# A gated cross-attention and FFN block: statistics one tile at a time, a table of buffers, and another order of TensorE's matmuls

## Chip, cores and metric

One core of a Trainium2 chip runs the whole program. The metric is the device time of one execution in microseconds; the time before is the median of three executions. The engines are TensorE (PE), VectorE (DVE), ScalarE (ACT), GpSimd (POOL) and SyncE (SP), which here only issues DMAs.

## The reference

```python
x = x + tanh(g_xattn) * xattn(layernorm(x), ctx)     # x 2048 x 256, ctx 1601 x 192
x = x + tanh(g_ffn) * ffn(layernorm(x))

def xattn(x, context):                               # 16 heads of 16
    q, k, v = x @ Wq.T + bq, context @ Wk.T + bk, context @ Wv.T + bv
    attn = softmax(einsum('bihd,bjhd->bhij', q, k) / 4)
    return einsum('bhij,bjhd->bihd', attn, v).reshape(...) @ Wo.T + bo

def ffn(x):                                          # 704 hidden
    xq = fake_quant(x)                               # one scale from max|x|, round, clip to int8
    h = fake_quant(silu(xq @ q(w_gate).T) * (xq @ q(w_up).T))
    return h @ q(w_down).T
```

All in float32. The softmax subtracts each row's maximum over all 1601 keys.

## The kernel before

**Tiling.** The 2048 rows of x are four blocks of 512, the 16 heads four groups of 4: 16 groups (block, heads), numbered n. Keys are 13 tiles of 128 (the last has 65). Each q and k value is kept as a high and a low part, so that a head takes 32 of the 128 partitions; a pair of heads lies in rows 0 to 63 and 64 to 127, and `KS` and `QS` hold k and q in that form. A matmul on one head thus uses one half of TensorE's rows.

**What a group needs.** (1) *Maxima*: scores with the queries in partitions, 26 chunks a group (`CHUNKS`, `NCH`). A chunk is two matmuls of 512 columns, one on each half, into two neighbouring banks (L875), and one VectorE reduction over both (L1153). Chunks 24 and 25 hold the keys left over, four tiles of 66 columns for each half (reduction L1156). VectorE turns the maxima (L1161, L1164), splits them into two parts (L1170, L1172), and SyncE moves them through DRAM into a row of `QS` (`shift`). (2) *Scores*: 52 tiles a group, keys in partitions, 512 queries in columns, one matmul each (L891), tile i on half i % 2, into three banks in turn. ScalarE takes the exponential of each into `probs` (L721), a ring of four buffers of four tiles. (3) *Products* with V, for each key tile four heads side by side in 32 columns each (L902), summed in bank `SCR` over the 13 key tiles. They are cut into quarters of 128 queries: 52 quarters a group. ScalarE copies the finished sum to U (L712, `output_out`) ahead of the exponential of the next group's tile `AHEAD`; the next group's first product waits for `u_ready`. U's row of sums then goes through DRAM to VectorE (`invert_sums`, L1178) and back as R, and GpSimd multiplies (L610).

**The order.** TensorE's program is written out. In group n its maxima belong to groups n+1 and n+2 (`EARLY` = 14 chunks ahead) and its scores are `AHEAD` = 9 tiles ahead of the products. A group is 17 visits: `MAXED[v]` chunks and `SCORED[v]` score tiles, mixed as chunk, two scores, chunk, the rest of the scores (or two scores, chunk, one score where there is one chunk), and then `VISITS[v]` quarters of product (`visit`, `product`). From visit `WHOLE` = 8 of the last but one group on no maxima are left; scores and products then go key tile by key tile. VectorE's order of reductions comes from `PLAN`.

**The front.** `START` lists k, q, v and transposed-x tiles that TensorE makes first, among them, in pairs, group 0's 26 maxima chunks and 14 of group 1 (`PAIRED`); `CLOSING` is the end of it, with the first nine score tiles and v tiles 8 to 12. ScalarE evicts each tile. For most k and q tiles both parts are written into one of `PSLOTS` = 6 slots of the `probs` buffer (L704, L705), GpSimd subtracts (`cut`, L544), SyncE stores them to DRAM (`parts_to_dram`, L406), and the loads of `KS` and `QS` read from there. The j-th such tile uses slot j % 6: the last six are q (0,1), (1,1), (0,2), (1,2), (0,3), (1,3) in slots 0 to 5. Slots 3 and 4 lie in `probs` ring buffer 0, slots 5 and 0 in buffer 1, slots 0, 1 and 2 in buffer 2; so the exponentials in `LAST` first wait for stores (`stored_parts`).

**Statistics of rows 512 to 2047** (for the layernorm). VectorE does `bn_stats` and `bn_aggr` of four row tiles in one block after maxima chunk 7 and of four more after chunk 9, and one reciprocal for all after chunk 12. ScalarE takes the three square roots ahead of v tile 5 and normalises tiles 4 to 7 ahead of k (1,3).

Of the kernel before, what the change touches and what calls it, by code (L numbers as in the profile page):

```python
# [53 lines left out]
PSLOTS = 6  # L54
ROOT_GUESS = 1597463007.0
# [25 lines left out]
AHEAD = 9  # L81
TILE0 = GH * KT
VISITS = [3] * 8 + [4] + [3] * 8
SCORED = [4] + [3] * 16
MAXED = [2] + [2, 1] * 8
# [34 lines left out]
WHOLE = 8  # L120
LATE = AHEAD + TILE0 * (NB * NG - 2) + sum(SCORED[:WHOLE])
# [21 lines left out]
def build(nc, x, ctxT, WqT, WkT, WvT, WoP, bq, bk, bv, bo, wg, wu, wd, g_x, g_f, clip_x, clip_d, out):  # L143
    with ExitStack() as ctx:
# [157 lines left out]
        CLOSING = [[("s", 0), ("s", 1), ("v", 8), ("s", 2)], [("v", 9), ("s", 3), ("s", 4), ("v", 10)], [("s", 5), ("v", 11), ("s", 6), ("s", 7), ("v", 12), ("s", 8)]]  # L302
        LAST = [e for tiles in CLOSING for e in tiles]
        last_v = [e for e in LAST if e[0] == "v"]
        ENDED = len(START) + len(last_v)
        SB = 4
# [7 lines left out]
        stored_by = lambda r, n: 16 * len([i for i in range(r, n, PSLOTS) if i])  # L314
        width = lambda e: KCH[e[2]][1] if e[0] == "k" else QB

        def parts_of(e):

            if e in slot_at:
                return slots[slot_at[e] % PSLOTS][:, :, 0:width(e)]  # L320
            return k_parts[:, :, KCH[e[2]][0]:KCH[e[2]][0] + width(e)]
# [27 lines left out]
        def _(sp):  # L349
# [50 lines left out]
            def parts_to_dram(e):  # L400

                kind, m, c = e
                n0, scr = (KCH[c][0], k_scr) if kind == "k" else (QB * c, q_scr)
                sp.wait_ge(parts_done, part_at[e] - HOST + 1)
                dst = scr.rearrange("s h d n -> (h d) s n")[P * m:P * m + P, :, n0:n0 + width(e)]
                sp.dma_start(dst, parts_of(e)).then_inc(parts_out[slot_at[e] % PSLOTS], 16)  # L406

            def in_dram(e):

                sp.wait_ge(parts_out[slot_at[e] % PSLOTS], stored_by(slot_at[e] % PSLOTS, slot_at[e] + 1))  # L410

# [227 lines left out]
        def _(act):  # L639
# [10 lines left out]
            def later_normalise(n):  # L650
                act.wait_ge(nbias_ready, 1)
# [11 lines left out]
            for i, e in enumerate(START):  # L663
# [4 lines left out]
                if e == ("v", 5, 0):  # L668
                    for n in range(1, 4):
                        sqrt_var(n)  # L670
                if e in (("k", 1, 3), ("q", 0, 1), ("q", 0, 2)):
                    later_normalise(c + 1 if kind == "q" else 1)
# [11 lines left out]
                else:  # L684
# [13 lines left out]
                    if j == PSLOTS:  # L698
# [3 lines left out]
                    if j > PSLOTS:  # L702
                        act.wait_ge(parts_out[j % PSLOTS], stored_by(j % PSLOTS, j))
# [23 lines left out]
            for e in LAST:  # L727
# [70 lines left out]
        def _(pe):  # L798
# [55 lines left out]
            def max_chunk(b, g, c):  # L854
# [3 lines left out]
                if c == 0:  # L858
# [6 lines left out]
                if b == 0 and g < 2 and c == QT:  # L865
                    pe.wait_ge(q_in[g], 48)
                if b == 0 and g < 2 and CHUNKS[c - 1][1] == 0 and r == 1:
                    pe.wait_ge(k_end_in[g], 96)
                pe.wait_ge(mx_reduced, NCH * n + c + 1)
                bank = 4 + 2 * (c % MXR)  # L870
                n0, w = (512 * r, 512) if r < MAIN else (NK - TAIL, TAIL)
                for k, (p, t) in enumerate(tiles):
                    for e in range(2):
                        r0 = HALF * e
                        mm = pe.matmul(PS[:, bank + e, k * w:k * w + w], QR[r0:r0 + HALF, g, p, P * t:P * t + P],  # L875
                                       KR[r0:r0 + HALF, PAIRS * g + p, n0:n0 + w], start=True, stop=True)
                mm.then_inc(mx_scores, 1)
# [107 lines left out]
            def maxima(u):  # L985

                n = u // NCH
                if n < NB * NG:
                    max_chunk(n // NG, n % NG, u % NCH)

            tile, unit, done = AHEAD, NCH + EARLY, 0
            for n in range(NB * NG):
                first = 0
                for v in range(len(VISITS)):
                    if n > NB * NG - 2 or (n == NB * NG - 2 and v >= WHOLE):
                        break
                    for u in range(MAXED[v] - 1):
                        maxima(unit + u)
                    for i in range(tile, min(tile + 2, NB * NG * TILE0)):
                        score_tile(i)  # L1000
                    maxima(unit + MAXED[v] - 1)
                    for i in range(tile + 2, min(tile + SCORED[v], NB * NG * TILE0)):
                        score_tile(i)
                    tile, unit = tile + SCORED[v], unit + MAXED[v]
                    visit(n, first, VISITS[v])
                    first += VISITS[v]
# [68 lines left out]
        def _(dve):  # L1075
# [16 lines left out]

            def inverse_root(n):
# [17 lines left out]
            def later_roots():  # L1111

                dve.wait_ge(std_ready, 4)
                dve.reciprocal(rstd[:, 4:TOK], std[:, 4:TOK]).then_inc(rstd_ready, 1)
                dve.wait_ge(rstd_ready, 2)
                dve.scalar_tensor_tensor(nbias[:, 4:TOK], mv[:, 4:TOK, 0], -1.0, rstd[:, 4:TOK], ALU.mult, ALU.mult).then_inc(nbias_ready, 1)
# [369 lines left out]
```

## Time and profile before

| | us |
|---|---|
| median of 3 executions | 692.84 (691.65 to 693.63) |
| profiled execution, own time | 692.01 |
| its span | 689.8 |
| TensorE matmul busy | 662.9 (96%) |
| VectorE busy | 595.7 (86%) |
| ScalarE busy | 524.4 (76%) |
| GpSimd busy | 114.1 (17%) |
| exponentials, L721, 832 of them | 435.8 |
| reductions, L1153, 384 of them | 449.7 |
| maxima matmuls, L875, 1024 of them | 189.8 |
| score matmuls, L891, 832 of them | 236.2 |
| product matmuls, L902, 3056 of them | 236.0 |

Times of rows count from the start of the span. Busy time of TensorE is that of pipelined matmuls whose ends are modelled. A group of rows that overlap counts once, so the busy time of a line can be less than count times mean. "[x <-A B]" in a timeline row is idle time of the engine ahead of it and what ended it. The front lasts to about 93, the 16 groups from there to 616 (the last U copy), the FFN after that.

### The profile page before, as it was taken

The page shows a single profiled execution, that of the slowest core. Times are in us where ns is not written, and L with a number is a line of the kernel's source. Part 1 is how long each engine was busy: PE and PEld are TensorE (multiplying, and loading weights), DVE is VectorE, ACT ScalarE, POOL GpSimd, SP SyncE. Part 2 cuts the span into 40 slices and gives each one's busy share as a digit, 9 for nine tenths or more (in the row PEclk, how much of TensorE's full clock was granted, in tenths as well). Part 3 has the DMA queues.
Part 4 walks back from the last instruction along what each step waited for, and adds up shares of the span by engine and source line. Part 5 has one row for each costly group of instructions (what it writes and reads, how often), then busy time and mean ns, then how long its engine had stood idle before and what let it go on. Part 6 is the DMA issues. An engine that isn't in the chain of part 4 may idle for free.

```text
span 689.8 us, 13969 instructions
## 1 busy us (share of the span) xinstructions
PE 662.9 (96%) x5609; PEld 323.5 (47%) x5612; DVE 595.7 (86%) x751; ACT 524.4 (76%) x982; POOL 114.1 (17%) x117
## 2 busy tenths in 40 slices
PE   8899699899999999999999999999999999998987
PEld 6454344344444444444444444444444444447474
DVE  6778459999999999999999999999999995688887
ACT  3246458788788888888888888888878887764965
POOL 4614800400000000000000000000000004200845
PEclk9959769999999999999999999999999999999998
DMA  8675600200001010101000100010000001000003
GB/s 210 181 206 188 218 1 3 65 15 26 17 28 29 9 29 17 35 10 36 10 27 11 35 11 27 11 34 12 26 19 2 12 9 54 8 3 1 0 1 123
DMA packets 26994, 30.32 MB, mean 44 GB/s; under 512 B 12001, under 2 KB 18658, under 8 KB 26930
## 3 DMA queue, kind: packets, MB, share of 16 engines
q1 hardware_dynamic: 25330, 26.55, 13.3%
q0 software_dynamic: 560, 2.16, 1.0%
q8 instruction: 44, 0.72, 0.4%
q10 hardware_dynamic: 1040, 0.72, 0.4%
q14 instruction: 20, 0.16, 0.1%
HBM read 17.32 MB, written 7.93 MB: 37 GB/s over the span
## 4 chain that ended last, share of the span: by engine, by line
PE 75%; DVE 11%; ACT 7%; issue 4%; DMA 2%; POOL 0%; ACTq 0%; DVEq 0%; POOLq 0%
PE PS L902 27%; PE PS L891 20%; PE PS L875 16%; DVE mx L1153 5%; ACT probs L721 3%; PE PS L835 2%; PE PS L967 2%; PE PS L802 1%; PE PS L1070 1%; ACT V L771 1%; PE PS L818 1%; PE PS L803 1%; DVE nparts L1170 1%; ACT U L712 1%; DMA q_scr<-probs 1%
## 5 line engine op out<-in xcount | busy, mean ns | idle before, releaser
L721 ACT ACTIVATE probs<-PS 128x512 f32<-128x512 f32 (+1 forms) x832 | 435.8, 601 | 92.0 <-PE PS L891 79.6
L1153 DVE TENSOR_REDUCE mx<-PS 128x2 f32<-128x1024 f32 x384 | 449.7, 1220 | 44.1 <-PE PS L875 34.1
L891 PE MATMUL PS<-QS,KS 64*128 64x512 f32 (+1 forms) x832 | 236.2, 439 | 4.1 <-ACT probs L721 3.3
L902 PE MATMUL PS<-probs,V 128*32 128x384 f32 (+5 forms) x3056 | 236.0, 408 | 0.0
L875 PE MATMUL PS<-KS,QS 64*128 64x512 f32 (+1 forms) x1024 | 189.8, 402 | 5.7 <-DVE mx L1153 4.4
L891 PEld LDWEIGHTS PS<-QS,KS 64*128 64x128 f32 (+1 forms) x832 | 100.7, 183 | 94.0 <-ACT probs L721 75.0
L875 PEld LDWEIGHTS PS<-KS,QS 64*128 64x128 f32 x1024 | 91.1, 189 | 107.3 <-issue 61.6
L902 PEld LDWEIGHTS PS<-probs,V 128*32 128x32 f32 (+1 forms) x3056 | 69.8, 109 | 93.7 <-issue 75.8
L610 POOL TENSOR_TENSOR big<-U,R 128x512 f32<-128x512 f32 x15 | 19.3, 1284 | 422.8 <-DMA R<-r_scr 422.8
L1156 DVE TENSOR_REDUCE mx<-PS 128x8 f32<-128x528 f32 x32 | 21.7, 682 | 13.5 <-PE PS L875 13.5
L846 PE MATMUL PS<-ident 128*128 128x128 f32 x214 | 27.3, 292 | 1.8 <-POOL ident L533 1.8
L846 PEld LDWEIGHTS PS<-ident 128*128 128x128 f32 x214 | 26.8, 207 | 2.6 <-POOL ident L533 1.8
L1056 PE MATMUL PS<-probs,QSf 128*128 128x512 bf16 (+1 forms) x93 | 21.8, 380 | 2.3 <-ACT probs L754 1.3
L626 POOL TENSOR_TENSOR KSf<-V 128x512 f32<-128x512 f32 x15 | 18.8, 1275 | 11.9 <-ACT V L773 11.9
L544 POOL TENSOR_TENSOR probs<-probs 128x512 f32<-128x512 f32 (+2 forms) x11 | 13.0, 1183 | 38.6 <-ACT probs L705 38.5
L1223 DVE SCALAR_TENSOR_TENSOR x_sb<-PS,scal,x_sb 128x512 f32<-128x512 f32 x8 | 5.9, 750 | 14.9 <-PE PS L967 13.3
L1070 PE MATMUL PS<-QSf,big 128*128 128x256 bf16 x96 | 15.4, 295 | 1.9 <-DVE big L1416 1.9
L802 PE MATMUL PS<-big 96*128 96x256 f32 (+1 forms) x26 | 11.9, 549 | 5.4 <-ACT V L658 5.4
L575 POOL TENSOR_SCALAR xn<-xn,winv 128x256 f32<-128x256 f32 (+1 forms) x14 | 7.2, 535 | 58.3 <-DVE winv L1143 58.3
L835 PE MATMUL PS<-big,probs 128*128 128x512 f32 x32 | 15.6, 610 | 1.0 <-ACT big L681 1.0
L771 ACT ACTIVATE V<-PS,winv 128x512 f32<-128x512 f32 (+1 forms) x24 | 16.2, 722 | 0.5 <-PE PS L1056 0.5
L1056 PEld LDWEIGHTS PS<-probs,QSf 128*128 128x128 bf16 (+1 forms) x96 | 8.7, 100 | 14.3 <-issue 3.1
(155 smaller groups left out, 381.9 us busy)
## 6 DMA issues: line engine op xcount, KB each, us to landing
QS<-q_scr SPq DMA_DIRECT2D x42, 128.0 KB
q_scr<-probs SPq DMA_DIRECT2D x7, 512.0 KB, 4.6
KS<-k_scr SPq DMA_DIRECT2D x6, 400.2 KB, 4.4
out<-xn SPq DMA_DIRECT2D x16, 128.0 KB, 1.7
R<-r_scr SPq DMA_DIRECT2D x60, 32.0 KB, 1.8
x_sb<-in_x SPq DMA_DIRECT2D x3, 512.0 KB, 6.5
KS<-probs SPq DMA_DIRECT2D x12, 100.1 KB, 3.0
KS<-probs SPq DMA_DIRECT2D x12, 100.0 KB, 2.4
```

The lines of the kernel that those rows point to most:

```text
L610: pool.tensor_tensor(dst, U[:, n % 2, :], R[:, :], ALU.mult).then_inc(u_free, 1)
L721: act.activation(probs[0:r, (i // GH) % PRING, j, :], PS[0:r, score_bank(i), :], ACT.Exp, scale=SCALE).then_inc(exp_done, 1)
L771: act.activation(silu[0:r, k % 4, :], PS[0:r, 2 * (k % 4), :], ACT.Silu, scale=winv[0:r, 0, i:i + 1]).then_inc(silu_ready, 1)
L835: mm = pe.matmul(dst[:, :], wq_sb[:, a, P * m:P * m + P], xnT[:, a, QB * c:QB * c + QB], start=(a == 0), stop=(a == 1))
L846: pe.matmul(PS[:, bank, 0:P], ident[:, :], ident[:, :], start=True, stop=True)
L875: mm = pe.matmul(PS[:, bank + e, k * w:k * w + w], QR[r0:r0 + HALF, g, p, P * t:P * t + P], KR[r0:r0 + HALF, PAIRS * g + p, n0:n0 + w], st ...
L891: pe.matmul(PS[0:r, score_bank(i), :], KR[r0:r0 + HALF, PAIRS * g + p, P * kt:P * kt + r], QR[r0:r0 + HALF, g, p, :], start=True, stop=Tru ...
L902: mm = pe.matmul(PS[32 * j:32 * j + 32, SCR, P * q0:P * q1], V[0:r, kt, GH * g + j, :], probs[0:r, (KT * n + kt) % PRING, j, P * q0:P * q1 ...
L1056: mm = pe.matmul(PS[0:r, 2 * (k % 4) + w, :], wT[:, w, a, P * i:P * i + r], xqT[:, a, QB * n:QB * n + QB], start=(a == 0), stop=(a == 1))
L1070: mm = pe.matmul(PS[:, t % 6, 0:D], hq[0:r, i, P * t:P * t + P], wdT[0:r, i, :], start=(i == 0), stop=(i == IT - 1))
L1153: dve.tensor_reduce(top[:, p, :, t], PS[:, bank:bank + 2, :], AX.X, ALU.max).then_inc(mx_reduced, 1)
L1156: dve.tensor_reduce(top[:, p, :, :], src, AX.X, ALU.max).then_inc(mx_reduced, 1)
```

## The change

Three edits:

- **Statistics.** Tiles 8 to 15 are done one at a time: `bn_stats` after chunks 6, 8, ..., 20 and `bn_aggr` after 7, 9, ..., 21. The reciprocals are three, after chunks 4, 16 and 24. The square roots move to v tile 0, k (1,3) and q (1,1); the first normalisation to k (1,2).
- **Buffers.** `SLOT` deals the slots: q (0,1), (1,1), (0,2), (1,2), (0,3), (1,3) now use 3, 4, 5, 0, 1, 2. The exponentials wait for slots 3 and 4 before tile 0, for 5 and 0 before tile 4, and for 1 and 2 before tile 8, which is no longer in `CLOSING` (`AHEAD` = 8).
- **Order.** A group is 19 steps of `ORDER`. A step is a list of (score tiles, chunk halves), done in this order, and the quarters of product behind it. A chunk's halves are separate (`max_half`), the first one on the half of TensorE's rows that the matmul before it did not use; the reduction is released by the second.

```diff
+SLOT = [0, 1, 2, 3, 4, 5, 3, 4, 5, 0, 1, 2]
-AHEAD = 9
+AHEAD = 8
-VISITS = [3] * 8 + [4] + [3] * 8
-SCORED = [4] + [3] * 16
-MAXED = [2] + [2, 1] * 8
+ORDER = [
+    ([], 1),
+    ([(2, 2), (1, 0)], 3),
+    ([(0, 2), (3, 2)], 4),
+    ([(1, 1), (1, 1)], 1),
+    ([(1, 1), (1, 1)], 3),
+    ([(0, 2), (3, 2)], 5),
+    ([(0, 2), (3, 2)], 3),
+    ([(2, 2), (1, 0)], 2),
+    ([(1, 2), (2, 2), (1, 0)], 1),
+    ([(0, 2), (2, 0)], 3),
+    ([(2, 2), (1, 1)], 3),
+    ([(0, 1), (2, 1), (1, 1)], 3),
+    ([(2, 2), (1, 0)], 3),
+    ([(0, 2), (3, 2)], 3),
+    ([(1, 2), (2, 0)], 3),
+    ([(1, 1), (1, 2), (1, 0)], 3),
+    ([(1, 2), (2, 1)], 3),
+    ([(2, 2), (1, 0)], 3),
+    ([(1, 2), (2, 2)], 2),
+]
...
-                if e == ("v", 5, 0):
-                    for n in range(1, 4):
-                        sqrt_var(n)
-                if e in (("k", 1, 3), ("q", 0, 1), ("q", 0, 2)):
+                if e in (("v", 0, 0), ("k", 1, 3), ("q", 1, 1)):
+                    sqrt_var((("v", 0, 0), ("k", 1, 3), ("q", 1, 1)).index(e) + 1)
+                if e in (("k", 1, 2), ("q", 0, 1), ("q", 0, 2)):
                     later_normalise(c + 1 if kind == "q" else 1)
...
-                for r in {0: (3, 4), GH: (5, 0), 2 * GH: (1, 2)}.get(e[1], ()):
+                for r in {0: (3, 4), GH: (5, 0)}.get(e[1], ()):
                     stored_parts(r)
                 exp_tile(e[1])
+            for r in range(1, 3):
+                stored_parts(r)
...
                 for k, (p, t) in enumerate(tiles):
-                    for e in range(2):
-                        r0 = HALF * e
-                        mm = pe.matmul(PS[:, bank + e, k * w:k * w + w], ...)
+                    mm = pe.matmul(PS[:, bank, k * w:k * w + w], ...)
+                if end:
+                    mm.then_inc(mx_scores, 1)
...
+                for v, (step, quarters) in enumerate(ORDER):
...
+                    for scores_here, halves in step:
+                        for i in range(tile, tile + scores_here):
+                            score_tile(i)
+                            side = i % 2
+                        tile += scores_here
+                        for h in range(half, half + halves):
+                            if h % 2 == 0:
+                                first_side = 1 - side
+                            maxima(h, first_side)
+                            side = first_side if h % 2 == 0 else 1 - first_side
+                        half += halves
+                    visit(n, first, quarters)
+                    first += quarters
...
                 reduce_chunk(0, 0, c)
-                if c in (7, 9):
-                    stats_of((c - 3) // 2)
-                if c == 12:
-                    later_roots()
+                if STAT0 <= c < STAT0 + 2 * (TOK - 8):
+                    t = 8 + (c - STAT0) // 2
+                    if (c - STAT0) % 2 == 0:
+                        stat_tile(t)
+                    else:
+                        var_tile(t, chained[0])
+                if c in ROOTS:
+                    later_roots(1 + ROOTS.index(c))
```

`WHOLE` is now worked out from `ORDER` (9), and the last but one group does one quarter more at that point to finish its key tile.

## Rows read from the trace of the kernel before

**Rows 1.** the page, busy us, share of the span and instructions of each engine

```profile
PE 662.9 (96%) x5609; PEld 323.5 (47%) x5612; DVE 595.7 (86%) x751; ACT 524.4 (76%) x982; POOL 114.1 (17%) x117
```

**Rows 2.** line L712, the copies to U: ns min/median/max, first and last start

```profile
L712 ACT ACTIVATE U<-PS x16: 597/617/618, 127.5 to 616.1; 128x512 f32<-128x512 f32 x16
```

**Rows 3.** timeline of ScalarE: start us, us, engine line op; three of these copies

```profile
260.34 0.62 ACT L712 ACTIVATE U<-PS 128x512 f32<-128x512 f32 x1
...
292.49 0.62 ACT L712 ACTIVATE U<-PS 128x512 f32<-128x512 f32 x1
...
325.37 0.62 ACT L712 ACTIVATE U<-PS 128x512 f32<-128x512 f32 x1
```

**Rows 4.** timeline of TensorE, end of one group and start of the next

```profile
287.80 0.86 PE L902 MATMUL PS<-probs,V 128*32 128x128 f32 x16
...
289.72 0.86 PE L902 MATMUL PS<-probs,V 128*32 128x256 f32 x16
290.51 0.50 PE L891 MATMUL PS<-QS,KS 64*128 64x512 f32 x2
...
291.07 0.42 PE L891 MATMUL PS<-QS,KS 64*128 64x512 f32 x1
291.42 0.85 PE L902 MATMUL PS<-probs,V 65*32 65x384 f32 x8
...
293.65 0.50 PE L891 MATMUL PS<-QS,KS 64*128 64x512 f32 x1 [0.24 <-ACT probs L721]
294.07 0.85 PE L902 MATMUL PS<-probs,V 128*32 128x384 f32 x8
```

**Rows 5.** timeline of all engines, the end of the front

```profile
57.08 2.96 SPq L406 DMA_DIRECT2D q_scr<-probs  x2
...
72.60 3.90 SPq L406 DMA_DIRECT2D q_scr<-probs  x4
73.34 0.49 PE L891 MATMUL PS<-QS,KS 64*128 64x512 f32 x2 [0.82 <-ACT probs L705]
73.76 0.70 PE L802 MATMUL PS<-big 96*128 96x256 f32 x2
...
74.83 0.50 PE L891 MATMUL PS<-QS,KS 64*128 64x512 f32 x1
...
79.79 1.08 ACT L721 ACTIVATE probs<-PS 128x512 f32<-128x512 f32 x2 [6.50 <-DMA q_scr<-probs]
...
92.68 0.79 PE L875 MATMUL PS<-KS,QS 64*128 64x512 f32 x2
...
99.60 0.49 PE L891 MATMUL PS<-QS,KS 64*128 64x512 f32 x2
```

**Rows 6.** stretches: length, busy us of each engine, TensorE's granted clock, DMA share, GB/s

```profile
34.00:51.00 17.00, 16.39 (x39) 8.23 (x40) 13.29 (x21) 6.68 (x16) 3.09 (x3) 0.50 0.73 207
...
75.00:78.40 3.40, 0.78 (x5) 0.31 (x5) 2.36 (x2) 0.00 (x0) 3.32 (x6) 1.00 0.95 353
79.00:99.00 20.00, 17.80 (x57) 9.01 (x61) 6.13 (x6) 9.88 (x21) 7.13 (x11) 0.50 0.26 88
```

**Rows 7.** the page, DMA issues: count, KB each, median us from issue to landing

```profile
q_scr<-probs SPq DMA_DIRECT2D x7, 512.0 KB, 4.6
```

**Rows 8.** timeline, the statistics among the maxima

```profile
30.51 1.39 DVE L1088 BATCH_NORM_STATS2 stats<-x_sb 128x6 f32<-128x256 f32 x4
...
33.48 0.51 PE L875 MATMUL PS<-KS,QS 64*128 64x512 f32 x2 [1.27 <-DVE mx L1153]
...
38.29 0.59 ACT L704 ACTIVATE probs<-PS,bk_sb 128x400 fp32r<-128x400 f32 x1 [10.09 <-DMA KS<-probs]
```

**Rows 9.** timeline of TensorE, a tail chunk

```profile
272.18 0.53 PE L875 MATMUL PS<-KS,QS 64*128 64x66 f32 x8
272.55 0.47 PE L891 MATMUL PS<-QS,KS 64*128 64x512 f32 x1
```

**Rows 10.** timeline of VectorE, the cast in a longer group

```profile
309.95 1.11 DVE L1170 CAST nparts<-nmT 128x32 fp32r<-128x32 f32 x1
```

More of the change, by code:

```diff
@@ L117 @@
 LASTP = EXTRAS.index(("p", 0))
-WHOLE = 8
-LATE = AHEAD + TILE0 * (NB * NG - 2) + sum(SCORED[:WHOLE])
+HALVES_OF = lambda step: sum(halves for _, halves in step)
+WHOLE = min(v for v in range(len(ORDER)) if sum(HALVES_OF(step) for step, _ in ORDER[:v]) >= 2 * (NCH - EARLY))
+LATE = AHEAD + TILE0 * (NB * NG - 2) + sum(scores for step, _ in ORDER[:WHOLE] for scores, _ in step)
 RING = [0, 1, 2, 6, 7]
@@ L312, in build @@
         slot_at = {e: i for i, e in enumerate(SLOTTED)}
-        stored_by = lambda r, n: 16 * len([i for i in range(r, n, PSLOTS) if i])
+        stored_by = lambda r, n: 16 * len([i for i in range(1, n) if SLOT[i] == r])
         width = lambda e: KCH[e[2]][1] if e[0] == "k" else QB
@@ L319, in parts_of @@
             if e in slot_at:
[L320 removed]
+                return slots[SLOT[slot_at[e]]][:, :, 0:width(e)]
             return k_parts[:, :, KCH[e[2]][0]:KCH[e[2]][0] + width(e)]
@@ L852, in _, with max_half @@
             keep_warm(WARM_MOVE, 7)
-            def max_chunk(b, g, c):
+            def max_half(b, g, c, e, end):
                 n = group(b, g)
                 tiles, r = CHUNKS[c]
-                if c == 0:
+                if not end and c == 0:
                     if b == 0:
@@ L983, in extra, with maxima @@
                 mm.then_inc(extra_mm, 1)
-            def maxima(u):
+            def maxima(half, first_side):
+                u = half // 2
                 n = u // NCH
                 if n < NB * NG:
-                    max_chunk(n // NG, n % NG, u % NCH)
-            tile, unit, done = AHEAD, NCH + EARLY, 0
+                    side = first_side if half % 2 == 0 else 1 - first_side
+                    max_half(n // NG, n % NG, u % NCH, side, half % 2 == 1)
+            tile, half, done = AHEAD, 2 * (NCH + EARLY), 0
+            side, first_side = 1, 0
             for n in range(NB * NG):
                 first = 0
-                for v in range(len(VISITS)):
+                for v, (step, quarters) in enumerate(ORDER):
                     if n > NB * NG - 2 or (n == NB * NG - 2 and v >= WHOLE):
                         break
[L997 to L1006, printed above, removed]
+                    for scores_here, halves in step:
[11 more added lines that the diff above has]
+                    first += quarters
+                if n == NB * NG - 2:
+                    visit(n, first, -first % QT)
+                    first += -first % QT
                 if n >= NB * NG - 2:
@@ L1091, in stats_of, with stat_tile, var_tile @@
                     dve.bn_aggr(mv[:, t, :], stats[:, t, :]).then_inc(var_ready, 1)
+            def stat_tile(t):
+                dve.wait_ge(x_in[t // 4], 16)
+                chained[0] += 1
+                dve.bn_stats(stats[:, t, :], x_sb[:, t, :]).then_inc(stat_ch, 1)
+            def var_tile(t, done):
+                dve.wait_ge(stat_ch, done)
+                dve.bn_aggr(mv[:, t, :], stats[:, t, :]).then_inc(var_ready, 1)
             def inverse_root(n):
```

43 lines of the change are left out of this document (24 added, 19 removed).

## The prediction

> **What bounds the kernel now.** I read the page first. TensorE is busy 96% of the span [rows 1] and most of the chain of waits is its own. A busy TensorE need not be at its peak, so I then took the distance between two copies of U, of which there is one per group: (616.1 - 127.5) / 15 = 32.6 us [rows 2], 32.15 in a clean group and 32.88 in its neighbour [rows 3]. 32.6 x 16 is three quarters of the span: the loop is where a small change counts 13 to 14 times.
>
> The timeline of TensorE in the clean group shows why [rows 4]. A visit is a run of 64-row matmuls and then a product (L902). Two neighbours on different halves of the rows start together and make one slot. From the visit's first score pair (290.51) to the third slot (291.07) are 0.56 us: 0.33 for the first slot, 0.23 for each later one. The last slot lasts about 0.34 until the product starts (291.42), and the product of three quarters holds TensorE until the next pair 0.79 us later (289.72 to 290.51). So a visit of three slots lasts 1.70 us (289.72 to 291.42), one of four 1.92 (287.80 to 289.72). Taken apart: 0.23 a slot, 0.21 a quarter of product, 0.34 for turning from pairs to products and back. 60 slots x 0.23 + 52 quarters x 0.213 + 17 turns x 0.34 = 13.8 + 11.1 + 5.8 = 30.7, and with two dearer tail chunks (0.2 each, below), one wait of 0.7 and some 0.3 for products that cross a key tile, 32.1. The measured period is 32.15: TensorE's order bounds the loop, with next to no wait in it.
>
> The front is different. ScalarE stands before its first exponential until 79.79, 6.5 us, for a store of q parts [rows 5]; TensorE does 0.78 us of work between 75 and 78.4, and from 79 to 99 its granted clock is 0.50, that is 1.2 GHz [rows 6].
>
> **Part 1, the table of buffers.** Before, slots 3 and 4, on which the first ring buffer of exponentials lies, held the parts of q (1,2) and (0,3), stored by the last DMAs: SyncE issues four from 72.60 [rows 5]. By the new table they hold q (0,1) and (1,1), issued from 57.08 on in under 3 us [rows 5] and long landed, so the first four exponentials need no wait. The fifth needs slots 5 and 0, that is q (0,2) and (1,2), the first two of those four DMAs; the ninth needs the last two. What is left of the wait: the second store is issued about 73.0; with the median landing of 4.6 us [rows 7] that is 77.6, and it can't be later than 79.7, when the old wait ended. I take 78.5, as four large stores queue on each other.
>
> Walk with prices at the full clock: S0 at 73.34, its exponential 73.9; the value tile beside it takes 1.07 us (73.76 to 74.83, [rows 5]). v9 75.8 to 76.9, its eviction till 77.5; v10 till 78.6; the fifth exponential 78.5, v10's eviction behind it till 79.4; v11 till 80.5, evicted 81.2; v12 till 82.3, evicted 82.9: the loop starts at 83.0. Before it started at 92.68 [rows 5]: 9.7 us earlier. The first two visits then ran partly at half clock: 92.68 to 99.60 is 6.9 us, where a group's first visit takes 2.65 (the product at 294.07 is that long after 291.42, [rows 4]) and a second of four slots 1.92. That gives another 2.3 us. Together 12.0.
>
> This hangs on the clock. Before, the clock fell after the stretch 75 to 78.4, in which TensorE did 0.78 us of work [rows 6]. In the walk the same stretch holds v9, two scores and most of v10, over 2 us, and no gap over 1 us. I take it that the clock stays at 2.4 GHz. The Trainium skill ("TensorE: Matmul & The Clock Gate", Part 1) says that the low clock is the default state and activity releases it; the trace agrees, 0.50 behind the idle stretch and 1.00 behind busy ones. By that rule alone I can't tell whether the thinner work of 75 to 83 is enough, so it is a rival below.
>
> **Part 2, the statistics.** Before, VectorE did two blocks among the maxima, each of four statistics (1.39 us together, the first at 30.51) and their four short aggregates, and TensorE stood 1.27 us behind the first [rows 8]. The same eight statistics and eight aggregates now follow single maxima, one operation each. VectorE is the bound until about 34; by the ninth maximum it has done two tiles' statistics instead of eight, but ScalarE can't evict the next k part before 38.29, when a DMA lands [rows 8], and then TensorE bounds. What comes earlier is the pair of chunks that waited behind the two blocks, by less than the 1.27. I take 0.8 us, between 0 (the DMA chain ahead of the shift swallows it) and 2.5 (TensorE keeps 2.4 GHz from 34 to 51, where it had half, [rows 6]). The remaining statistics and the roots lie beside work of TensorE, which bounds from there on, and cost nothing; without that cover each tile costs VectorE 0.45 us, 2 in all.
>
> **Part 3, the order in a group.** Counted over the new list, pairing neighbours of different halves:
>
> - slots: 57 for 60, -3 x 0.23 = -0.7;
> - visits with a turn: 18 for 17, +0.34. The Trainium skill ("TensorEngine Tiling (Array Packing)", Key Properties) has a rule against this: a change of tiling mode drains the engine, while tiles of one mode run in parallel. The rows agree: about 0.34 us a visit go on turning [rows 4];
> - the tail chunks. Before, its eight 66-column matmuls alternate sides, four pairs in 0.37 to 0.45 us ([rows 9], 272.18 to 272.55). Now four stand on one side and then four on the other, and a side takes one each 0.11: two chains of 0.44 for one. Both tails are in one visit, with four scores; its fourth score would wait for an exponential anyway until 1.2 us after the first, and now comes 1.55 after it. A plain fourth slot comes at 0.69. So +0.86, less the 0.4 that tails cost before: +0.46;
> - the first entry of the list is a product of one quarter with nothing ahead of it. It belongs to the next group and needs the U copy, and so it stands right behind the last product of the group. The copy starts 1.98 us after the last visit's first score (290.51 to 292.49, [rows 3, 4]), three exponentials being ahead of it in ScalarE, and lasts 0.62: free at 2.60, seen at 2.65. The new last visit has four slots (1.13) and two quarters (0.45): done at 1.58. TensorE stands 1.07 us, +1.07. Behind it all pairs of the next group wait;
> - gone: the wait of the fourth score for an exponential behind the copy (it starts at 293.65, [rows 4], and the product at 294.07; without the wait that is 291.42 + 0.79 + 0.33 + 2 x 0.23 + 0.34 = 293.34): -0.7;
> - maxima now come in halves, the second up to a slot later: VectorE has some 2 us of slack a group and some half chunks will stand for it, 0 to 0.7; I take +0.2, as most such waits fall on the idle side of a slot.
>
> Sum -0.7 + 0.34 + 0.46 + 1.07 - 0.7 + 0.2 = +0.67 us a group; I take 0.65. The bounds: 0 (if scores of the other side fill the waits) and 1.2. Every other group has VectorE's cast held while GpSimd multiplies by R, 1.11 us for 32 columns [rows 10], and is 0.73 longer [rows 3]. VectorE's work ahead of the cast keeps its order, so I take the same groups to collide; if none or all do, that is 6 or 7 x 0.73, -5 or +5 us, which I keep in the range.
>
> 13 periods x 0.65 = 8.5. The first group has no copy ahead: +0.1. The last two have one of the group waits, and enter the part that ScalarE bounds (three exponentials and the copy's start in 1.98 us: 0.49 each) with about three tiles fewer scored: 0.65 + 1.3 = 1.9. Sum 10.5 slower.
>
> **Total.** -12.0 - 0.8 + 10.5 = -2.3 us on 692.01, the profiled execution's own time (span 689.8 and 2.2 around it): 689.7. That execution is 0.83 below the median 692.84; so 690.5.
>
> **Rivals.**
>
> - *The group's wait is filled.* U is free earlier, or the half chunks let VectorE and TensorE slip past each other so that the loop loses nothing: 692.84 - 12.8 + 2 = 682. For it: 57 slots are fewer than 60. Against it: ScalarE's order, three exponentials ahead of the copy, can be read in [rows 3, 4]. 20%.
> - *The clock falls after all.* In the walk from 75 to 83 TensorE has gaps of 0.5 to 0.9 us; if it is set to 1.2 GHz there, about 20 us follow at half, as before (79 to 99, [rows 6]), now lying on the loop's first visits. A visit of 1.9 us becomes about 3.3; of the 12.0 some 4 to 5 are left: -4.5 - 0.8 + 10.5 = +5, 698. It ends slower from the point at which the front gives back under 10. The same end comes if the stores land later because nothing else in the queue moved. 15%.
> - *The loop costs over 0.9 a group*, by VectorE's waits not being hidden: 13 x 1.0 + 2.4 - 12.8 = +2.6, 695.5. 12%.
> - *The table doesn't do what it says*: the fifth exponential waits to 79.7 and v9 to v12 queue behind it; the loop starts near 84.5: -0.8, 692. 8%.
> - *The forecast* as summed, 687 to 693 with its own bounds: 45%.
>
> The likeliest is the forecast: 690.5. The range of 8 in 10 leaves out the far ends of the first two rivals: 683 to 697. A change under 0.3% (2.1 us) can't be told from none. Faster by more: the first rival (0.20) and somewhat over two thirds of the forecast's case, as its sum of -2.3 lies near the bound and the front may give more (0.32), 0.52. Slower by more: the clock (0.14), the loop (0.08), 0.22. Within: 0.26.
>
> **What would show it.** Right: first exponential near 73 to 74 and no DMA wait over 1 us ahead of it; the clock at 1.00 from 75 to 100; the first product near 82 to 83; the first U copy near 115; periods of U near 32.8 and 33.5, with a wait of TensorE's L902 for ScalarE's L712 of about 1.05 us, 15 times; the 66-column matmuls in a run of about 0.9 us. Wrong: a clock of 0.50 past 80, periods at or under 32.3, no wait for L712, or VectorE waits for L875 that sum to more than before.

## The result and the profile after

The changed kernel takes 680.11 us (median of four executions, 679.03 to 681.79) against 692.25 for the kernel before, measured beside it: a ratio of 0.9824, 95% interval 0.9807 to 0.9841. The profiled execution took 679.81, 12.2 less than the 692.01 of before. The forecast was 690.5 in a range of 683 to 697: faster was right, by 2 us where it is 12.

The page of the changed kernel: busy time of each engine (us, share of the span, instructions), the clock in 40 slices, and two groups of TensorE's matmuls with busy us, mean ns and the idle time ahead of them with what ended it.

```profile
PE 642.7 (95%) x5601; PEld 313.5 (46%) x5604; DVE 596.7 (88%) x755; ACT 527.0 (78%) x982; POOL 114.3 (17%) x117
...
PEclk9999999999999999999999999999999999999999
...
L930 PE MATMUL PS<-probs,V 128*32 128x128 f32 (+4 forms) x3048 | 240.6, 408 | 13.7 <-ACT U L732 13.2
L897 PE MATMUL PS<-KS,QS 64*128 64x512 f32 (+1 forms) x1024 | 238.3, 402 | 8.1 <-DVE mx L1201 7.3
```

TensorE is busy 20 us less than in [rows 1] with eight instructions fewer: work that ran at 1.2 GHz now runs at 2.4. The product L930 (L902 before) waits 13.2 us for the copy of U, which is a new wait. These are the same stretches as in [rows 6], with two more (length, busy us and instructions of each engine, TensorE's granted clock, DMA share, GB/s):

```profile
34.00:51.00 17.00, 14.03 (x54) 6.74 (x55) 16.78 (x27) 9.80 (x22) 3.09 (x3) 1.00 0.69 210
75.00:78.40 3.40, 3.36 (x16) 1.81 (x15) 2.36 (x2) 2.28 (x6) 3.40 (x6) 1.00 0.88 266
79.00:99.00 20.00, 19.88 (x199) 9.41 (x199) 17.76 (x20) 16.31 (x32) 3.86 (x6) 1.00 0.06 24
...
110.00:112.90 2.90, 1.85 (x23) 0.59 (x20) 2.83 (x5) 1.90 (x5) 1.15 (x3) 1.00 0.00 0
113.00:118.00 5.00, 5.00 (x42) 1.89 (x40) 4.99 (x5) 3.86 (x8) 4.53 (x7) 1.00 0.02 2
```

All are at 1.00. From 34 to 51 before stood at 0.50 [rows 6]. Now the end of the front, timeline of all engines (start us, us, engine line op, idle before and its releaser):

```profile
52.85 2.56 SPq L427 DMA_DIRECT2D q_scr<-probs  x2
...
68.19 3.50 SPq L427 DMA_DIRECT2D q_scr<-probs  x4
...
70.00 0.51 PE L919 MATMUL PS<-QS,KS 64*128 64x512 f32 x2 [0.83 <-ACT probs L725]
70.62 1.08 ACT L741 ACTIVATE probs<-PS 128x512 f32<-128x512 f32 x2 [0.67 <-PE PS L919]
...
74.00 1.09 ACT L741 ACTIVATE probs<-PS 128x512 f32<-128x512 f32 x2
...
79.12 0.42 PE L930 MATMUL PS<-probs,V 128*32 128x128 f32 x8 [0.47 <-ACT V L679]
```

The 6.50 us wait of [rows 5] is gone: the first exponential follows the first scores by 0.62, and the pair at 74.00 holds the fifth, without a wait for a DMA. The loop starts at 79.12, where it started at 92.68 [rows 5]. But 3.3 of these 13.6 us were there before the table could give anything: the first scores stand at 70.00 for 73.34.

Then the copies to U, one a group (timeline of ScalarE):

```profile
111.11 0.62 ACT L732 ACTIVATE U<-PS 128x512 f32<-128x512 f32 x1
144.22 0.62 ACT L732 ACTIVATE U<-PS 128x512 f32<-128x512 f32 x1
...
243.02 0.62 ACT L732 ACTIVATE U<-PS 128x512 f32<-128x512 f32 x1
275.63 0.62 ACT L732 ACTIVATE U<-PS 128x512 f32<-128x512 f32 x1
309.12 0.62 ACT L732 ACTIVATE U<-PS 128x512 f32<-128x512 f32 x1
```

A clean period is now 32.60 to 32.68 and a longer one 33.48 to 33.56, against 32.15 and 32.88 [rows 3]. Cut at these copies, the two executions compare so:

| stretch | before, us | after, us | difference | forecast |
|---|---|---|---|---|
| to the first U copy | 127.46 | 111.11 | -16.35 | -12.7 |
| first period | 34.97 | 33.11 | -1.86 | +0.65 |
| the next 12 periods | 390.2 | 395.2 | +5.0 | +7.8 |
| the last two periods | 63.5 | 65.2 | +1.7 | +1.9 |
| last copy to the end | 73.7 | 73.4 | -0.3 | 0 |

The spans differ by 11.8 us where 2.3 were forecast. Three stretches miss: the part before the first copy gives 3.65 more, the first period 2.5 more, the loop costs 2.8 less.

### The profile page after: what moved, and what is told of

It reads as the page before. It is cut to its first block, busy times and chain, and to the rows that moved or that the text cites. A ratio compares the mean times of both kernels' runs of the same rounds, so it can differ in the third digit from the quotient of the medians.

```text
span 678.0 us, 13956 instructions
## 1 busy us (share of the span) xinstructions
PE 642.7 (95%) x5601; PEld 313.5 (46%) x5604; DVE 596.7 (88%) x755; ACT 527.0 (78%) x982; POOL 114.3 (17%) x117
## 4 chain that ended last, share of the span: by engine, by line
PE 75%; ACT 12%; DVE 9%; issue 2%; DMA 1%; ACTq 0%; DVEq 0%
PE PS L930 30%; PE PS L919 21%; PE PS L897 15%; ACT probs L741 6%; DVE mx L1201 4%; PE PS L995 2%; PE PS L857 2%; PE PS L868 2%; ACT KSf L799 1%; ACT V L793 1%; ACT big L803 1%; ACT U L732 1%; DMA probs<-in_WkT 1%; ACT V L795 1%; PE PS L824 1%
## 5 line engine op out<-in xcount | busy, mean ns | idle before, releaser
L930 PE MATMUL PS<-probs,V 128*32 128x128 f32 (+4 forms) x3048 | 240.6, 408 | 13.7 <-ACT U L732 13.2
L897 PE MATMUL PS<-KS,QS 64*128 64x512 f32 (+1 forms) x1024 | 238.3, 402 | 8.1 <-DVE mx L1201 7.3
L919 PE MATMUL PS<-QS,KS 64*128 64x512 f32 (+1 forms) x832 | 244.3, 437 | 0.8 <-ACT probs L725 0.8
L919 PEld LDWEIGHTS PS<-QS,KS 64*128 64x128 f32 (+1 forms) x832 | 111.0, 180 | 110.5 <-ACT probs L741 95.1
L897 PEld LDWEIGHTS PS<-KS,QS 64*128 64x128 f32 x1024 | 114.4, 185 | 72.1 <-DVE mx L1201 43.6
L930 PEld LDWEIGHTS PS<-probs,V 128*32 128x32 f32 (+1 forms) x3048 | 67.0, 108 | 120.2 <-issue 60.1
L1107 PE MATMUL PS<-QSf,big 128*128 128x256 bf16 x96 | 14.0, 275 | 3.1 <-DVE big L1468 1.9
L1445 DVE TENSOR_REDUCE hmx<-KSf 128x1 f32<-128x512 f32 (+1 forms) x24 | 15.0, 672 | 0.0
```

Of the source, the lines that this page charges most:

```text
L897: mm = pe.matmul(PS[:, bank, k * w:k * w + w], QR[r0:r0 + HALF, g, p, P * t:P * t + P], KR[r0:r0 + HALF, PAIRS * g + p, n0:n0 + w], start= ...
L919: pe.matmul(PS[0:r, score_bank(i), :], KR[r0:r0 + HALF, PAIRS * g + p, P * kt:P * kt + r], QR[r0:r0 + HALF, g, p, :], start=True, stop=Tru ...
L930: mm = pe.matmul(PS[32 * j:32 * j + 32, SCR, P * q0:P * q1], V[0:r, kt, GH * g + j, :], probs[0:r, (KT * n + kt) % PRING, j, P * q0:P * q1 ...
```

## The experiments

Each is named by its edit; ratios are to the kernel before on the same chip, and "S0" is the start of the first score matmul (73.34 before, 70.00 after).

### Each part alone, and without the order

The statistics part alone is the kernel before with `later_roots(n)`, `stat_tile` and `var_tile` and their calls; the table alone:

```diff
+SLOT = [0, 1, 2, 3, 4, 5, 3, 4, 5, 0, 1, 2]
-                return slots[slot_at[e] % PSLOTS][:, :, 0:width(e)]
+                return slots[SLOT[slot_at[e]]][:, :, 0:width(e)]
```

the order alone:

```diff
-AHEAD = 9
-VISITS = [3] * 8 + [4] + [3] * 8
+AHEAD = 8
+ORDER = [([], 1), ([(2, 2), (1, 0)], 3), ([(0, 2), (3, 2)], 4), ...]
-            def max_chunk(b, g, c):
+            def max_half(b, g, c, e, end):
```

and the fourth kernel is the changed one with `VISITS`, `AHEAD = 9` and whole chunks again.

Statistics alone:

> The kernel before with the one-tile-at-a-time statistics alone. Theory C (clock): the extra gain of the front is that TensorE no longer stands 1.27 us at 32 and so keeps 2.4 GHz from 34 to 51. Then the clock is 1.00 in 34 to 51, the first score comes at about 70.0 for 73.3, the wait for the store of q parts stays (its DMAs are issued 3.3 us earlier too), and the time is 692.25 - 3.3 = 689. Rival O (order): the statistics give the 0.8 us that I reckoned, the rest of the front's gain belongs to the table: 691.5, first score at 72.5.

Table alone:

> The kernel before with the new table of buffers alone (statistics and order as before). Theory C: half clock in 34 to 51 stays, first score at 73.3, no wait for stores, the clock stays 1.00 from 75 to 100, the loop starts about 82.5 for 92.7 and its first visits run at full clock: 692.25 - 12 = 680. The clock's fall in the first group with the weights' maximum (130 to 133 before) is there or not; if it stays, it is the new order that took it away. Rival: without the earlier statistics the walk after the first score has gaps long enough for the clock to fall: half clock past 78 and 685 or more.

Order alone:

> The kernel before with the new order in a group alone (AHEAD 8, 19 steps, halves on alternating sides). Theory C: the order costs time: 12 periods of +0.4 us, 1.7 us in the last two groups, and perhaps -2 in the group with the weights' maximum: 692.25 + 4.9 + 1.7 - (0 to 2) = 697 to 699. Rival O: the order is where the unforeseen gain lies: 690 or less.

Statistics and table, old order:

> The changed kernel with the old order in a group (AHEAD 9), that is statistics and table alone. Theory C: the front's 16.3 us are kept and the loop's periods are 32.15 and 32.88 again: 692.25 - 16.3 = 676, and 674 if the clock's fall near the weights' maximum is gone too; faster than the changed kernel (680.1) by 4 to 6. Rival O: slower than the changed kernel, 684 or more, as the order's gain is missing.

| kernel | median us | ratio, 95% | S0 | first U copy | first period | next 12 |
|---|---|---|---|---|---|---|
| statistics | 686.83 | 0.9927, 0.9903 to 0.9952 | 70.89 | 121.90 | 35.07 | 390.4 |
| table | 680.85 | 0.9837, 0.9818 to 0.9857 | 73.23 | 114.74 | 35.53 | 390.4 |
| order | 697.16 | 1.0071, 1.0048 to 1.0093 | 74.41 | 127.34 | 33.12 | 396.2 |
| statistics and table | 675.94 | 0.9783, 0.9745 to 0.9820 | 70.14 | 111.67 | 34.98 | 390.4 |

Against 692.5 of before: statistics -5.7, table -11.7, order +4.6. The sum, -12.8, is about what the three do together. The table does what was forecast for it (first copy 12.7 earlier, 12.0 reckoned). The statistics give -4.9 on top of the table by the medians (680.85 to 675.94) and 3.8 by the spans of the two profiled executions (677.8 and 674.0), of which 3.1 stand at S0, where 0.8 was reckoned. And the order costs some 4 us, not 10.5. By the medians that is 4.2 (675.94 to 680.11), but the two intervals overlap, as one of the four executions of statistics and table took 680.72 (mean granted clock 0.979, the others 0.994 to 0.997). The spans say the same, 674.0 and 678.0, and so do the periods (390.4 and 395.2) and the order alone, whose interval lies above 1: the changed kernel without it is the better one.

The stretch 34 to 51 is at 0.50 in the three kernels with neither the statistics part nor added matmuls. It is at 1.00 in seven of the eight with the statistics part; in the eighth, the last of this document, it is 0.90, with half clock from 44.7 to 48.1. The statistics alone and the table alone:

```profile
34.00:51.00 17.00, 13.71 (x54) 6.64 (x54) 16.83 (x28) 9.38 (x21) 3.09 (x3) 1.00 0.70 197
```

```profile
34.00:51.00 17.00, 16.47 (x40) 8.32 (x41) 13.29 (x21) 6.73 (x17) 3.08 (x3) 0.50 0.72 206
```

In 17 us TensorE does 54 instructions instead of 40. VectorE, the engine whose order was changed, is busy 16.8 instead of 13.3: it was fed slower before.

The order alone shows how far S0 moves by itself. Up to S0 its TensorE, VectorE and ScalarE run the same instructions as before, yet S0 stands at 74.41 for 73.34: the clock is low there for 20.4 us (33.3 to 53.7) and not for 17.1 (34.1 to 51.2). With the same low stretch, before and table alone differ by 0.11.

### The clock without the statistics' move

Is it the clock or the order of VectorE that brings S0 forward? Three kernels keep the two old blocks of statistics and give TensorE matmuls of no use. First at one place in the front:

```diff
+WARM_GAP = 10
...
+                    if m == 5:
+                        for _ in range(WARM_GAP):
+                            pe.matmul(dst[:, 3 * P:4 * P], ident[:, :], ident[:, :], start=True, stop=True)
                     mm = value(m, dst)
```

> The kernel before with ten 128-column matmuls of the unit matrix ahead of v tile 5 (about 31 us, where TensorE stands 1.27 us later anyway); their result is read by nobody. It changes no order on VectorE or ScalarE. Theory C: TensorE's clock stays 1.00 from 34 to 51 and the first score comes at about 71 as with the new statistics: 692.5 - 2.4 to - 5.5 = 687 to 690. Rival: what the new statistics gave came from VectorE's order: clock or not, the time stays at 692.5 or is 1 us worse.

693.72 us, ratio 1.0018 (1.0004 to 1.0033). The clock fell all the same, later: it is low from 40.9 to 51.2. Timeline of TensorE ahead of that:

```profile
30.86 2.50 PE L843 MATMUL PS<-ident 128*128 128x128 f32 x20
...
37.24 0.49 PE L879 MATMUL PS<-KS,QS 64*128 64x512 f32 x2 [0.80 <-DVE mx L1157]
38.37 0.49 PE L879 MATMUL PS<-KS,QS 64*128 64x512 f32 x2 [0.64 <-DVE mx L1157]
```

The added matmuls (two instructions each) cover the stall behind the first block of statistics; the one behind the second block, 0.80 and 0.64, is still there, and the fall stands behind it instead. The expected S0 of about 71 did not come: it is 73.05, so this run tells of the clock's whereabouts and not of its price. Then at three places, `WARM_GAP = {5: 10, 6: 8, 7: 8}`:

> The kernel before with unit-matrix matmuls (128 columns, read by nobody) ahead of v tiles 5, 6 and 7: 10, 8 and 8. With those ahead of tile 5 alone the clock fell at 41 instead of 34 and the first score came at 73.05. Theory C: with the clock at 1.00 until 51 and later, VectorE's order as before, the first score comes at 71 to 71.5 (the dummies take 1.7 us of TensorE), and the time is 687 to 690. Rival V (VectorE's order): the first score stays at 73 although the clock is full, as TensorE then waits for reductions behind the two blocks of statistics.

691.70 us, ratio 0.9999 (0.9983 to 1.0015). The clock stays at 1.00 from 34 to 77, but S0 is 72.36, between the two expectations. That these matmuls stand in TensorE's way themselves (2.05 us for one block of 8) is the likely reason, and the next run bears it out. It puts them only where TensorE stood idle, behind the wait that the next tile has anyway:

```diff
+WARM_AFTER = {("v", 5, 0): 5, ("k", 1, 2): 3, ("v", 6, 0): 4, ("k", 1, 3): 2, ("v", 7, 0): 3}
...
+                        if WARM_AFTER.get(e):
+                            pe.wait_ge(evac, tile - SB + 1)
+                            for _ in range(WARM_AFTER[e]):
+                                pe.matmul(PS[:, tile % SB, 0:P], ident[:, :], ident[:, :], start=True, stop=True)
```

> The kernel before with unit-matrix matmuls, read by nobody, only where TensorE stands for VectorE anyway: 5 behind v tile 5, 3 behind k (1,2), 4 behind v 6, 2 behind k (1,3), 3 behind v 7 (some 0.2 us each). The statistics stay in their two blocks. Theory C: the clock stays 1.00 from 34 to 51 and, as the dummies cost no path this time, the first score comes at 70.5 to 71.5 for 73.3, nearly as with the new statistics (70.9), and the time is about 2 to 5 us under before: 687 to 690. Rival V (VectorE's order gives the gain): clock full, first score at 72.5 or later, time 691 or more.

691.28 us, ratio 0.9981 (0.9965 to 0.9998). Its timelines of TensorE (ahead of the block of maxima, then S0) and of ScalarE:

```profile
32.01 1.28 PE L938 MATMUL PS<-ident 128*128 128x128 f32 x10
33.45 0.50 PE L876 MATMUL PS<-KS,QS 64*128 64x512 f32 x2 [0.16 <-DVE mx L1158]
...
70.81 0.51 PE L892 MATMUL PS<-QS,KS 64*128 64x512 f32 x2 [0.82 <-ACT probs L706]
...
76.08 1.09 ACT L722 ACTIVATE probs<-PS 128x512 f32<-128x512 f32 x2 [5.33 <-DMA q_scr<-probs]
```

and its stretch:

```profile
34.00:51.00 17.00, 14.87 (x73) 9.47 (x74) 15.86 (x23) 9.35 (x22) 3.10 (x3) 1.00 0.61 197
```

The 1.27 us of [rows 8] are filled (0.16 are left), the clock is 1.00, and S0 is 70.81, as with the statistics alone (70.89), though VectorE still does them in two blocks. So the 2.5 us at S0 are the clock's, and the order of VectorE matters by the idle stretches that it opens for TensorE. The time as a whole was expected at 687 to 690 and missed that: 1.1 us are left of the 2.5.

So where does the rest of the 5.7 us of the statistics alone come from? Not from the clock in this stretch. SyncE's stores of q parts, timeline with the statistics alone:

```profile
53.26 3.04 SPq L407 DMA_DIRECT2D q_scr<-probs  x2
...
68.89 3.67 SPq L407 DMA_DIRECT2D q_scr<-probs  x4
```

and with matmuls in the gaps:

```profile
54.54 2.96 SPq L407 DMA_DIRECT2D q_scr<-probs  x2
...
70.18 3.11 SPq L407 DMA_DIRECT2D q_scr<-probs  x4
```

Against 57.08 and 72.60 [rows 5] the clock brings the stores 2.5 and 2.4 us forward, and the move of the statistics and roots 1.3 more. The first exponential, which waits for them, follows: 79.79, 76.08, 74.53. Which of the moved instructions gives the 1.3 was not tried. The clock of the next stretch has a share too: behind S0 it is low for 20.4 us before (78.5 to 98.9) and with matmuls in the gaps (75.4 to 95.9), and for 17.1 with the statistics alone (77.1 to 94.2). And the 3.4 us by which the first copy of U comes earlier with matmuls in the gaps (124.06) are mostly lost again: its 13 periods take 427.6 for 425.2, since the first is 35.8 for 35.0, and of the 12 others 8 are longer ones and not 6. Why is not known.

### The wait for U

```diff
-    ([], 1),
-    ([(2, 2), (1, 0)], 3),
+    ([(2, 2), (1, 0)], 4),
```

> The changed kernel without its first step ([], 1); the next step does four quarters instead of three. Nothing else moves. If the wait of TensorE for the copy of U (1.05 us in the changed kernel's trace, 15 times) is a loss of the whole program, the wait goes, a visit of pairs stands in its place and each period falls by 1.0: 680.1 - 15 = 665. If another engine sets the period there (VectorE's reductions, ScalarE's exponentials) the wait goes and turns up at another line: 675 or more.

668.74 us, ratio 0.9650 (0.9631 to 0.9669), 11.4 below the changed kernel where 15 were expected. The boundary of a group in the changed kernel, timeline of ScalarE and TensorE:

```profile
272.50 3.26 ACT L741 ACTIVATE probs<-PS 128x512 f32<-128x512 f32 x6 [0.29 <-PE PS L919]
...
274.78 0.64 PE L930 MATMUL PS<-probs,V 65*32 65x256 f32 x8
276.30 0.43 PE L930 MATMUL PS<-probs,V 128*32 128x128 f32 x8 [0.88 <-ACT U L732]
276.65 0.50 PE L919 MATMUL PS<-QS,KS 64*128 64x512 f32 x2
```

and without the lone quarter:

```profile
271.46 0.64 PE L929 MATMUL PS<-probs,V 65*32 65x256 f32 x8
272.02 0.51 PE L918 MATMUL PS<-QS,KS 64*128 64x512 f32 x2
...
273.05 1.06 PE L929 MATMUL PS<-probs,V 128*32 128x512 f32 x8
```

In the changed kernel the lone quarter starts 1.52 after the product ahead of it, whose two quarters take some 0.45: 1.07 of waiting, with the exponentials (six in a row from 272.50) and then the copy, 275.63 to 276.25, ahead of it on ScalarE. Without it the scores follow after 0.56, and the copy is done beside them. A clean period falls from 32.64 to 31.57, by 1.07, below the 32.15 of before. Of 15 x 1.07 = 16 us 11.4 are gained: the first period is 33.20 for 33.11, the last two together take 65.8 for 65.2, and between them 5 periods are longer ones where 4 were. In the profiled execution the clock fell from 562.4 to 565.8, in the last period, which is 32.0 for 30.4. It remains the largest single effect of the order, and the way to a better kernel.

### The tails and the sides

Both 66-column tails side by side instead of one side after the other (in `max_half`, nothing on the first half; on the second, both):

```diff
+                    for s in sides:
+                        r0 = HALF * s
+                        mm = pe.matmul(PS[:, bank - e + s, k * w:k * w + w], QR[r0:r0 + HALF, g, p, P * t:P * t + P], ...)
```

> The changed kernel with the eight 66-column matmuls of a tail chunk in pairs on both sides again, all at the place of the second half. By my price a chain of four on one side costs 0.44 us and two chains 0.88; pairing gives back 0.3 us a group (one of the two is hidden by an exponential's wait): 680.1 - 14 x 0.3 = 676. Rival: scores beside the chains hide them: 680.

681.87 us, ratio 0.9853 (0.9812 to 0.9893). The visit with the tails, changed kernel, timeline of TensorE:

```profile
256.16 0.50 PE L919 MATMUL PS<-QS,KS 64*128 64x512 f32 x1
256.16 0.64 PE L897 MATMUL PS<-KS,QS 64*128 64x66 f32 x6
...
257.39 0.49 PE L919 MATMUL PS<-QS,KS 64*128 64x512 f32 x1
...
257.81 0.43 PE L930 MATMUL PS<-probs,V 128*32 128x128 f32 x8
```

and tails paired:

```profile
257.38 0.50 PE L926 MATMUL PS<-QS,KS 64*128 64x512 f32 x1
257.38 0.64 PE L904 MATMUL PS<-KS,QS 64*128 64x66 f32 x6
...
258.61 0.50 PE L926 MATMUL PS<-QS,KS 64*128 64x512 f32 x1
...
259.04 0.43 PE L937 MATMUL PS<-probs,V 128*32 128x128 f32 x8
```

1.65 and 1.66 us from the first score to the product; clean periods 32.65 in both. Pairing gains nothing, as the rival expectation had it: the fourth score comes 1.23 after the first in either, where 1.55 was reckoned. ScalarE sets that time. In the changed kernel the third and fourth scores start at 256.90 and 257.39, and the exponentials that they follow end at 256.85 and 257.33; with tails paired the distances are the same. So the tails lie beside waits that the scores have anyway, and this run can't tell what two chains of them cost by themselves.

Always the same side first for a chunk's first half (`first_side = 0` for `1 - side`):

> The changed kernel with each chunk's first half always on rows 0 to 63, whatever went before. If a matmul beside one on the same half waits for it, the count of slots goes up by some 4 a group: +0.9 us a period, 680.1 + 13 = 693. Rival: the order of the halves is worth nothing, as TensorE takes them in parallel anyway: 680.

687.23 us, ratio 0.9930 (0.9909 to 0.9951): 7.1 slower than the changed kernel, between the expectations of 693 and 680. Clean periods of 32.90: choosing the side is worth 0.27 us a period, where the count of slots had some 0.9. The profiled execution, with a span of 683.8 for 678.0, has the rest in the first period (33.65 for 33.11), in one more of the longer periods, and behind the last copy of U, where its clock is low for 6.8 us.

### The first period

Every kernel with the old order except one has a first period of 35.0 to 35.9 us, and its clock low for 3.4 us near its start. Before, timelines of VectorE and TensorE:

```profile
125.24 1.74 DVE L1141 TENSOR_REDUCE wsc<-xn 128x6 f32<-128x1536 f32 x1
...
128.56 0.50 PE L875 MATMUL PS<-KS,QS 64*128 64x512 f32 x2 [1.33 <-DVE mx L1153]
129.70 0.79 PE L875 MATMUL PS<-KS,QS 64*128 64x512 f32 x2 [0.41 <-DVE mx L1153]
```

The maximum over a weight holds VectorE 1.74 us, TensorE stands 1.33 and 0.41 behind it, and from 129.7 to 133.1 the clock is 0.50. So, on statistics and table, this maximum goes in three pieces between three maxima:

```diff
+                if w == 0:
+                    link(dve.tensor_reduce(wsc[:, 0, 4:6], wv[:, 4:6, :], AX.X, ALU.max, apply_absolute_value=True))
...
+                        if n == 0 and KT - 4 <= s < KT - 2:
+                            i0 = 2 * (s - KT + 4)
+                            dve.wait_ge(wload, 32)
+                            link(dve.tensor_reduce(wsc[:, 0, i0:i0 + 2], w_f[:, i0:i0 + 2, :], AX.X, ALU.max, apply_absolute_value=True))
```

> Statistics and table alone (675.9, first period 34.98, clock 0.50 from 115.0 to 118.4) with VectorE's 1.7 us maximum over the gate weights in three pieces of two tiles, at three places in the order instead of one. If the clock's fall there comes from TensorE standing behind that one operation, it goes, and the first period drops to about 33: 675.9 - 2 = 674. If the fall has another source, nothing moves.

674.94 us, ratio 0.9750 (0.9725 to 0.9775), 1.0 less than without it, a difference that the two intervals leave open. Stretches around that place, statistics and table alone:

```profile
112.00:114.90 2.90, 1.75 (x12) 0.94 (x16) 2.90 (x4) 1.61 (x4) 2.81 (x7) 1.00 0.01 3
115.00:118.40 3.40, 3.40 (x27) 1.75 (x23) 2.92 (x3) 2.15 (x5) 3.02 (x3) 0.50 0.02 2
```

and with the maximum split:

```profile
112.00:114.90 2.90, 2.44 (x21) 1.04 (x24) 2.90 (x3) 2.83 (x7) 2.81 (x7) 1.00 0.00 1
115.00:118.40 3.40, 3.35 (x36) 1.45 (x28) 3.40 (x4) 2.54 (x6) 3.02 (x3) 1.00 0.03 3
```

TensorE does 2.44 us for 1.75 ahead of the place, and the clock doesn't fall. The first period is 32.50 for 34.98. Of these 2.5 us the first copy of U gives 1.4 back, as it comes at 113.06 for 111.67. The first two pieces now stand ahead of it at 104.65 and 107.63, where the whole stood at 109.44; that they delay maxima of the first group is argued, not shown. In the changed kernel the same maximum stands at its old size (L1189, 1.74 us at 109.48) and the clock stays up, 1.85 us of work in the 2.90 from 110.00. It hangs on little: with the tails paired, and nothing else changed, the clock falls for 3.4 us again (113.5 to 116.9) and the first period is 34.51 for 33.11.

Both together, the lone quarter gone and the maximum split:

> The changed kernel without the lone quarter (668.7) and with the gate weights' maximum in three pieces. There the clock didn't fall in that group (first period 33.20 against 31.6 after it). Theory: what is left is VectorE's own 2 us, which TensorE waits out once; in pieces it falls in VectorE's slack: 667 to 668.5.

667.39 us, ratio 0.9640 (0.9613 to 0.9667): the fastest of all, 12.7 below the changed kernel. The split adds 1.35 to the lone quarter's removal, a difference that the two intervals leave open too. In the profiled executions the last period is 30.3 for 32.0, since the clock fell in the other one, and that alone is more than the difference.

## Why the prediction missed

Of the 9.5 us by which the span came out below the sum, 3.65 lie ahead of the first copy of U, 2.5 in the first period, 2.8 in the next 12 and 0.5 behind them. By the experiments the 3.65 are 2.3 of the statistics, 0.7 of the table and 0.65 of the order. No one term would have mended the forecast; all were off the same way.

**The table: right.** No DMA wait stands ahead of the first exponential, the clock is 1.00 from 75 to 100, and the loop begins 9.1 us behind S0, where the walk had 9.7. Alone it moved the first copy of U by 12.7 for 12.0. The rival that the clock falls from 75 on did not come: TensorE does 3.36 us in 75 to 78.4, not the "over 2" of the walk.

**The statistics: right place, wrong size.** This is the step whose mechanism was missed. The prediction put them at 0.8, and had 2.5 as a far bound, that TensorE keeps 2.4 GHz from 34 to 51. Added to the table they bring the first copy of U 3.1 forward and are worth 3.8 by the spans, 4.9 by the medians. The argument for the small value was that ScalarE's next k part waits for a DMA until 38.29 [rows 8], so that an earlier pair of maxima is hidden. That is beside the point: what the wait of 1.27 us and the shorter ones behind it cost was not so much of VectorE's chain but the clock of the 17 us that followed. The row for it, 0.50 [rows 6], stood next to the one of the wait and they were priced apart. With the matmuls in the gaps the clock's part is shown, 2.5 us at S0 of 3.3. The last 0.8 isn't explained: S0 is 70.89 with the statistics alone and 69.84 to 70.33 in the seven kernels that have the table too. That the move of statistics and roots brings SyncE's stores 1.3 forward besides is measured, its cause only argued.

**The first period: no term at all.** The stretch 129.7 to 133.1 at half clock was not among the rows of the prediction. The new order removes it by luck of its spacing, 1.9 less in a period reckoned 0.65 more.

**The loop: mechanism right, 0.65 for 0.41 a group.** The wait for U is there at the size given, 1.07, 15 times. The clean period is 0.49 longer, not 0.65. One mis-sized term is the tails, +0.46. Their visit takes 1.65 up to the product and a plain one of four slots 1.13, which is 0.52, less the 0.4 of before: +0.12. (The prediction's 0.69 for a plain fourth slot was a slip: by its own 0.33 and twice 0.23 that is 0.79.) The other is the wait for maxima, +0.2.

TensorE's idle time doesn't show it: of the 7.3 us of L897 1.99 lie in these 12 periods, all in the longer ones, and of the 4.4 of L875 none. But in the clean period from 176.88 two visits of three slots take 1.03 and 1.13 up to the product for 0.90, and in each a half chunk starts 0.06 after VectorE's reduction has freed its banks (195.57 behind 195.51, 204.38 behind 204.33), while TensorE's other half works. That is 0.36 for 0.2. With 0.12 and 0.36 the terms sum to +0.49; two visits of four slots take another 0.12 together, which leaves the sum that much too high.

The rest is that 4 of the 12 periods are longer ones where 6 were, 0.9 us. "The same groups collide" was false for the new order (4 to 6 in the kernels with it), and with matmuls of no use in the front it was 8 in two of three kernels; statistics, table and both left the six as they were.

**The end: right.** Last two periods +1.7 for +1.9.

The range ended at 683 though the text had its parts for less: the first rival at 682, with the far bound of the statistics (2.5 for 0.8), gives 680.3.

## What to carry to other kernels

List every low stretch of TensorE's clock with what stood ahead of it, and give each a term: here the filling of gaps, one of them 1.27 us long, brought the next phase 2.5 us forward. Follow such a gain to the end before you bank it, as the program kept 1.1 of it. Don't read "no idle time" of TensorE as "no wait" where two halves of its rows work beside each other. And in an order of matmuls, a product that needs another engine's copy should have scores between it and what the copy waits for: one entry of a list was worth 11.4 us, more than the rest of the order gained or lost.

## What the chip showed

A wait of 1.27 us stood ahead of 17 us at 1.2 GHz, waits of 1.33 and 0.41 ahead of 3.4 us, of 0.80 and 0.64 ahead of 10 us; none is a long idle time. The stretch ahead of the first fall, in the kernel before and with matmuls of no use in its gaps:

```profile
30.70:34.10 3.40, 2.02 (x8) 1.00 (x8) 3.37 (x10) 0.00 (x0) 0.00 (x0) 1.00 0.46 114
```

```profile
30.70:34.10 3.40, 3.09 (x18) 2.23 (x18) 3.37 (x10) 0.00 (x0) 0.00 (x0) 1.00 0.45 111
```

VectorE's work is the same; TensorE is busy 2.02 us in the one and 3.09 in the other, and 0.50 follows in the one alone. The Trainium skill ("TensorE: Matmul & The Clock Gate", A second HAM failure mode: psum-queue depth-cycling) tells of a kernel that idles briefly between groups of matmuls and whose clock goes back and forth between its two levels. The trace agrees, with 1.75 us of work in 2.90 and 0.50 right behind it, and 2.44 in 2.90 and no fall.

But the gap and the work right ahead don't settle it. From 41.30 to 44.70 the changed kernel does 2.06 us of work and stands 1.23 in one piece, nearly as the kernel before in the stretch above, and its clock stays at 1.00. The last kernel of this document does 2.31 in the same stretch, with a wait of 1.09, and 0.50 follows from 44.7 to 48.1. No run here shows what decides between them.
